# An early table from five groups instead of six, and three expert blocks interleaved with the last attention group

### What is the reference?

```python
x: (16, 128, 128)   ctx: (16, 77, 128)     # B x L x D, B x S x D
def xattn(c, s):                            # c = layernorm(x), s = ctx
    c2s = softmax((c Wq_c + bq_c)(s Wk_s + bk_s)^T * scale) (s Wv_s + bv_s)
    s2c = softmax((s Wq_s + bq_s)(c Wk_c + bk_c)^T * scale) (c Wv_c + bv_c)
    s2c = interp_linear(s2c, 128)           # 77 -> 128 rows
    gate = sigmoid([c2s, s2c] Wg^T + bg)
    return gate * c2s + (1 - gate) * s2c
def ffn(xt):                                # xt = layernorm(x).reshape(2048, 128)
    top_v, top_i = top_k(xt gate_w^T + gate_b, 2)          # 8 experts
    act = (xt w0[e]^T + b0[e]) * silu(xt w1[e]^T + b1[e])  # hidden 256
    return sum over the two choices of softmax(top_v) * (act w2[e]^T + b2[e])
x = x + tanh(g_xattn) * xattn(layernorm(x), ctx)
x = x + tanh(g_ffn) * ffn(layernorm(x))
```

### Which lines change?

`EARLY_G` goes from 6 to 5. The early table's steps go from round 11 to round 9 and use bank 0 instead of bank 3. The loops of rounds end after round 10 (`NG + 3` rounds); the last group's remaining steps are written out behind them, with F1 of blocks 0 to 2, F4, F5 and F6 of block 0 between them, and 12 idle products are left of those of rounds 11 and 12. SP loads the 12 early blocks together, writes all pads itself (ScalarE wrote four), and loads the weights of 12 blocks ahead of its wait for the later table. The load of the Silu table moves into round 9. The group counts (`Rcount`) are made one round earlier, and the three steps of the later table one block later.

```diff
...
 NBLK = 2 * T // L + E - 1
-EARLY_G = 6
+EARLY_G = 5
 K = 12
...
 REST = NBLK - K
-AHEAD = 6
+AHEAD = 4
 NW = 6
...
             sp.wait_ge(s_scat, 16 * 2 * G * EARLY_G)
-            for j in range(8):
+            for j in range(K):
                 load_block(j)
...
                 load_weights(j)
+            for e in range(4, E):
+                write_pad(e)
             for j in range(8, K):
-                load_block(j)
-            for j in range(8, 10):
                 load_weights(j)
...
             sp.wait_ge(s_scat2, 16 * 2 * G * (NG - EARLY_G))
-            for j in range(K, 10 + AHEAD):
+            for j in range(K, K + 4):
                 load_block(j)
...
-            for j in range(10, NBLK):
-                stage(load_block, j + AHEAD)
+            for j in range(K, NBLK):
                 load_weights(j)
+                stage(load_block, j + 4)
                 if j == NBLK - 8:
...
-            for i in range(13):
+            for i in range(NG + 3):
                 step(B7, i - 3)
                 step(B2, i - 2)
+                once(act.preload_act_table, i == NG + 1, ACT.Silu)
                 step(A4, 2 * i - 2)
...
-            act.preload_act_table(ACT.Silu)
-            act.wait_ge(s_padm, 1)
-            write_pad = pad_writer(act, mybir.EngineType.Activation)
...
-            for k in range(-3, NBLK):
+            last = NG - 1
+            Wth(last - 1)
+            F2(0)
+            D5(last)
+            Dcp(last)
+            F2(1)
+            F5(0)
+            F2(2)
+            Wth(last)
+            for k in range(0, NBLK):
                 stage(F5, k + 1)
                 stage(F2, k + 3)
-                once(write_pad, 0 <= k < 4, k + 4)
...
                 dve.wait_ge(s_ecnt, 1)
-                link(dve.tensor_scalar(full_i[:, :], bank[3][0:E, 0:1], 1.0 / L, -0.498, ALU.mult, ALU.add))
+                link(dve.tensor_scalar(full_i[:, :], bank[0][0:E, 0:1], 1.0 / L, -0.498, ALU.mult, ALU.add))
                 dve.tensor_scalar(full[:, :], full_i[:, :], cst[0:E, C_LIST:C_LIST + 1], None, ALU.subtract).then_inc(s_etabv, 1)
...
-            for i in range(13):
-                once(early_experts, i == EARLY_G + 5)
+            for i in range(NG + 3):
                 once(LSt, i == 0, 0)
...
                 step(Rpos, i - 5)
-                once(early_rows, i == EARLY_G + 5)
+                once(early_counts, i == EARLY_G + 4)
                 step(Dap, i - 4)
-                step(Rcount, i - 5)
                 step(C3a, i - 3)
...
                 step(C3c, i - 3)
+                once(early_experts, i == EARLY_G + 4)
                 once(LSt, i == 0, 1)
...
                 step(C5, i - 3)
+                once(early_rows, i == EARLY_G + 4)
                 step(Wgap, i - 4)
...
                 step(Rboth, i - 4)
+                step(Rcount, i - 4)
                 step(Rlate, i - 4)
...
                 once(Lnb, i == 0, 1)
-                once(early_counts, i == EARLY_G + 4)
                 step(Rplace, i - 4)
...
-            table_counts()
             dve.wait_ge(s_b2, 16)
...
-            for k in range(0, NBLK + 2):
+            last = NG - 1
+            Rpos(last - 1)
+            Dap(last)
+            Rlog(last)
+            Rmax(last)
+            Ridx(last)
+            Wgap(last)
+            Roh(last)
+            Rboth(last)
+            Rcount(last)
+            Rlate(last)
+            Rdest(last)
+            F6(0)
+            Rplace(last)
+            Wrows(last)
+            Rpos(last)
+            table_counts()
+            for k in range(1, NBLK + 2):
                 stage(load_expert, k - 1)
...
                 stage(F10b, k - 2)
-                once(table_experts, k == 0)
-                once(table_rows, k == 2)
-                once(table_ends, k == 4)
+                once(table_experts, k == 1)
+                once(table_rows, k == 3)
+                once(table_ends, k == 5)
...
                 pe.wait_ge(s_cntg, EARLY_G)
-                pe.wait_ge(s_ptc, NG)
-                pe.matmul(bank[3][0:E, 0:1], hot[:, EARLY_G, G, :], one16[:, 0:1], start=True, stop=True).then_inc(s_ecnt, 1)
+                pe.wait_ge(s_tT, NG)
+                pe.matmul(bank[0][0:E, 0:1], hot[:, EARLY_G, G, :], one16[:, 0:1], start=True, stop=True).then_inc(s_ecnt, 1)
...
-            for i in range(13):
+            for i in range(NG + 3):
                 once(fold_gate, i == 2)
-                once(early_count_products, i == EARLY_G + 5)
-                once(idle_products, i >= NG + 3, 24, 0)
+                once(early_count_products, i == EARLY_G + 4)
                 step(R2, i - 5)
-                once(early_sums, i == EARLY_G + 5)
-                once(early_table_products, i == EARLY_G + 5)
-                once(idle_products, i == NG + 3, 12, 0)
                 step(C1a, i - 3)
+                once(early_sums, i == EARLY_G + 4)
                 step(A3, 2 * i - 1)
...
                 step(C4, i - 3)
+                once(early_table_products, i == EARLY_G + 4)
                 step(A1, i)
...
-            pe.wait_ge(s_cntg, NG)
-            pe.wait_ge(s_rkr, NG)
-            pe.matmul(bank[1][0:E, 0:1], hot[:, NG, G, :], one16[:, 0:1], start=True, stop=True)
-            pe.matmul(bank[1][0:1, 8:8 + E], one16[:, 0:1], hot[:, NG, G, :], start=True, stop=True).then_inc(s_cnt, 1)
             pe.wait_ge(s_etable, 1)
...
-            for k in range(-3, NBLK + 1):
+            def counts():
+                pe.wait_ge(s_cntg, NG)
+                pe.wait_ge(s_rkr, NG)
+                pe.matmul(bank[1][0:E, 0:1], hot[:, NG, G, :], one16[:, 0:1], start=True, stop=True)
+                pe.matmul(bank[1][0:1, 8:8 + E], one16[:, 0:1], hot[:, NG, G, :], start=True, stop=True).then_inc(s_cnt, 1)
+            last = NG - 1
+            idle_products(12, 2)
+            R2(last - 1)
+            F1(0)
+            D4(last)
+            F1(1)
+            D6(last)
+            F4(0)
+            F1(2)
+            R2(last)
+            counts()
+            for k in range(0, NBLK + 1):
                 stage(F4, k + 1)
...
                 stage(F1, k + 3)
-                once(sums, k == -1)
-                once(table_products, k == 1)
+                once(sums, k == 0)
+                once(table_products, k == 2)
                 stage(load_expert, k)
```

More of the change, by code:

```diff
@@ L803, in early_experts @@
                 dve.wait_ge(s_etabv, 1)
-                dve.tensor_scalar(taken[:, 0:1], bank[3][0:E, 1:2], float(K), None, ALU.min)
-                link(dve.tensor_tensor(taken[:, 1:2], bank[3][0:E, 1:2], full[:, :], ALU.subtract))
+                dve.tensor_scalar(taken[:, 0:1], bank[0][0:E, 1:2], float(K), None, ALU.min)
+                link(dve.tensor_tensor(taken[:, 1:2], bank[0][0:E, 1:2], full[:, :], ALU.subtract))
                 dve.scalar_tensor_tensor(taken[:, 2:3], taken[:, 1:2], float(K), taken[:, 0:1], ALU.min, ALU.subtract)
@@ L810, in early_rows @@
                 dve.wait_ge(s_etab, 2)
-                link(dve.tensor_copy(es_e[:, :, :].rearrange("p a j -> p (a j)"), bank[3][0:1, 16:16 + 2 * K]))
+                link(dve.tensor_copy(es_e[:, :, :].rearrange("p a j -> p (a j)"), bank[0][0:1, 16:16 + 2 * K]))
                 dve.tensor_scalar(e_i[:, 0:K], es_e[:, 0, :], E - 1.0, None, ALU.min)
@@ L1090, in early_count_products @@
                 pe.wait_ge(s_cntg, EARLY_G)
-                pe.wait_ge(s_ptc, NG)
-                pe.matmul(bank[3][0:E, 0:1], hot[:, EARLY_G, G, :], one16[:, 0:1], start=True, stop=True).then_inc(s_ecnt, 1)
+                pe.wait_ge(s_tT, NG)
+                pe.matmul(bank[0][0:E, 0:1], hot[:, EARLY_G, G, :], one16[:, 0:1], start=True, stop=True).then_inc(s_ecnt, 1)
             def early_sums():
                 pe.wait_ge(s_etabv, 1)
-                pe.matmul(bank[3][0:E, 1:2], cst[0:E, C_UT:C_UT + E], full[:, :], start=True, stop=True).then_inc(s_etab, 1)
+                pe.matmul(bank[0][0:E, 1:2], cst[0:E, C_UT:C_UT + E], full[:, :], start=True, stop=True).then_inc(s_etab, 1)
             def early_table_products():
                 pe.wait_ge(s_etabv, 2)
-                pe.matmul(bank[3][0:1, 16:16 + K], ones[0:E, 0:1], cmp_e[:, :], start=True, stop=True)
-                pe.matmul(bank[3][0:1, 16 + K:16 + 2 * K], taken[:, 2:3], cmp_e[:, :], start=True, stop=True).then_inc(s_etab, 1)
+                pe.matmul(bank[0][0:1, 16:16 + K], ones[0:E, 0:1], cmp_e[:, :], start=True, stop=True)
+                pe.matmul(bank[0][0:1, 16 + K:16 + 2 * K], taken[:, 2:3], cmp_e[:, :], start=True, stop=True).then_inc(s_etab, 1)
             def sums():
```

### What did one profiled run look like?

How to read it: one execution, slowest core, us unless ns; L and a number is a source line. 1 busy time by engine, 2 the same in 40 slices (tenths; PEclk the granted TensorE clock), 3 DMA queues, 4 the chain that set the end, 5 groups by cost and what they waited for, 6 DMA issues and landing times.

```text
span 164.0 us, 3873 instructions
## 1 busy us (share of the span) xinstructions
PE 131.6 (80%) x1088; PEld 121.2 (74%) x1088; DVE 105.4 (64%) x510; ACT 89.9 (55%) x290; POOL 82.1 (50%) x95
## 2 busy tenths in 40 slices
PE   7977999989889987695749999399999999994000
PEld 7967998968768766484649989289999999993000
DVE  0824756899999998874505586247766677666451
ACT  3356698879687765401314566167667776761000
POOL 6230301027867787786372246426666676667300
PEclk9999999999999999959675999999999999999555
DMA  4999500001110121112985683799989979716486
GB/s 154 321 299 379 140 2 4 0 0 47 35 56 33 38 65 35 33 65 33 364 241 148 170 209 100 209 288 303 306 267 299 276 210 299 221 59 210 157 289 194
DMA packets 23066, 26.87 MB, mean 164 GB/s; under 512 B 3142, under 2 KB 15638, under 8 KB 22790
## 3 DMA queue, kind: packets, MB, share of 16 engines
q1 hardware_dynamic: 19766, 21.39, 44.1%
q0 software_dynamic: 2272, 4.72, 8.3%
q10 hardware_dynamic: 1008, 0.52, 1.1%
HBM read 19.84 MB, written 6.78 MB: 162 GB/s over the span
## 4 chain that ended last, share of the span: by engine, by line
PE 35%; issue 16%; POOL 16%; DMA 12%; DVE 9%; SPq 5%; ACT 4%; DVEq 0%; POOLq 0%; ACTq 0%
POOL y_rows L438 10%; PE bank L1168 7%; PE bank L945 6%; POOL xs_lists L411 5%; DMA y_rows<-yb,xb 3%; DMA yin<-y_rows 2%; DMA xs_lists<-pad 2%; DMA wb<-in_w 2%; DMA xb<-xs_lists 2%; PE bank L1022 2%; SPq L319 2%; PE bank L1179 2%; PE bank L1000 2%; PE bank L997 2%; PE bank L1024 2%
## 5 line engine op out<-in xcount | busy, mean ns | idle before, releaser
L438 POOL DMA_INDIRECT y_rows<-yb,xb x39 | 37.3, 957 | 29.2 <-DVE yb L916 16.3
L1168 PE MATMUL bank<-xT,wb 128*128 128x128 f32 x312 | 44.3, 288 | 3.4 <-DMA wb<-in_w 3.1
L1168 PEld LDWEIGHTS bank<-xT,wb 128*128 128x128 f32 x312 | 40.4, 202 | 4.2 <-DMA wb<-in_w 3.6
L411 POOL DMA_INDIRECT xs_lists<-rows,pos x32 | 32.0, 1001 | 14.8 <-issue 10.5
L575 ACT ACTIVATE sl<-bank,wb 128x128 f32<-128x128 f32 x78 | 28.7, 368 | 17.5 <-PE bank L1168 14.3
L904 DVE SCALAR_TENSOR_TENSOR aT<-bank,wb,sl 128x128 f32<-128x128 f32 x78 | 23.6, 343 | 5.9 <-ACT sl L575 5.8
L912 DVE TENSOR_TENSOR yr<-bank,b_B 128x128 f32<-128x128 f32 x39 | 11.3, 291 | 20.8 <-PE bank L1179 19.9
L1179 PE MATMUL bank<-w_f,aT 128*128 x156 | 23.8, 276 | 0.5 <-DVE aT L904 0.5
L1179 PEld LDWEIGHTS bank<-w_f,aT 128*128 128x128 f32 x156 | 20.6, 193 | 0.7 <-issue 0.7
L570 ACT ACTIVATE xT<-bank 128x128 f32<-128x128 f32 x39 | 10.8, 277 | 10.8 <-PE bank L1157 10.8
L945 PE MATMUL bank<-one 128*128 128x128 bf16 x168 | 15.2, 269 | 1.0 <-POOL one L384 1.0
(11 more groups left out here) (175 smaller groups left out, 252.9 us busy)
## 6 DMA issues: line engine op xcount, KB each, us to landing
wb<-in_w SPq DMA_DIRECT2D x39, 258.0 KB, 3.6
xb<-xs_lists SPq DMA_DIRECT2D x39, 66.0 KB, 3.1
w_f<-in_w SPq DMA_DIRECT2D x1, 1024.0 KB, 9.9
yin<-y_rows SPq DMA_DIRECT2D x1, 1024.0 KB, 5.5
yin<-y_rows SPq DMA_DIRECT2D x4, 256.0 KB, 4.1
out<-x_res SPq DMA_DIRECT2D x4, 256.0 KB, 2.6
y_rows<-yb,xb POOLq DMA_INDIRECT x39, 3.4
x_res<-in_x SPq DMA_DIRECT2D x1, 512.0 KB, 6.5
```

The source lines that it names most:

```text
L411: pool.indirect_dma_start(xs, bass.IndirectOffsetOnAxis(ap=pos[:, g, k, j:j + 1], axis=0), rows[:, G * g + j, k, :], None).then_inc(s_scat ...
L438: pool.indirect_dma_start(ys, bass.IndirectOffsetOnAxis(ap=xb[:, j, D:D + 1].bitcast(I32), axis=0), yb[:, j, :], None).then_inc(s_land[j % ...
L1168: ins = pe.matmul(h_bank(j, h)[:, n * 128:n * 128 + 128], w, xT[:, j % 2, :], start=True, stop=True)
```

### How long did it take before?

| | before |
|---|---|
| time, median of 3 runs | 165.78 us (165.46 to 165.92) |
| profiled execution: its own time, its span | 165.77 us, 164.0 us |
| PE (TensorE) busy | 131.6 us, 80% |
| DVE (VectorE) busy | 105.4 us, 64% |
| ACT (ScalarE) busy | 89.9 us, 55% |
| POOL (GpSimd) busy | 82.1 us, 50% |
| DMA, mean rate over the span | 164 GB/s |
| first layer of the blocks (L1168): PE busy, idle before it | 44.3 us, 3.4 us |
| transfers to landing: weights of a block, rows of a block | 3.6 us, 3.1 us |

### Did it help?

The kernel now needs 3.2% less time.

| | before | after |
|---|---|---|
| time, median | 165.74 us | 160.33 us (159.44 to 161.41, 4 runs) |
| ratio to before, with its 95% interval | | 0.9678 [0.9603, 0.9753] |
| profiled execution: its own time, its span | 165.77 us, 164.0 us | 161.41 us, 159.4 us |
| first layer of the blocks: idle time of PE before it | 3.4 us | 0.0 us |

The change gives 3.2%, 5.4 us, where 8.5 us were forecast. Some executions of a kernel take up to 3% longer than its others; the ratios leave these out, the medians and ranges in the experiments contain them.

The account below looks back on a forecast made before the run. TensorE was taken to set the pace from 84 us, its start set by a serial chain through the early table. Gains of 7 + 3 = 10 us at most, less 1.5, gave 8.5 us, so 157.3 us, range 154.5 to 161.5 us.

Parts of the forecast that it names:

- less 1.5 us: Deduction for the table's steps in the attention rounds and block 12's waits on the last groups' scatters: 1.5 us.
- the first term: Block 0's first layer starts near 77.7 us instead of 84.83 us; this 7 us gain carries to block 3.
- the second term: At 105.53 us, TensorE's 2.82 us wait for block 10's weights closes, giving about 3 us back.
- the time at which the early table is ready: Table moved two rounds up, before group 5's one-hots: ready at about 67 us instead of 75.4 us.
- the time from the finished table to the landing of block 0: Table ready at about 67 us, then group 4's scatters and the weights in front; block 0 lands at about 74.5 us.
- The first three blocks start slowly as before: Same slow start expected at the first blocks: 1.93 us for eight products, 1.16 us once it is over.
- the strongest way to a slower kernel: TensorE stays slow through the first twelve blocks: nine more cost 10.8 us, about 168 us; chance of slower 0.06.
- The tail: The end of the kernel, claimed to stay as it was.

### Why the forecast came out as it did

**The direction and the range were right; the shares of the two terms were not.** 157.3 us were forecast from two terms: 7 us from an earlier first block, 3 us from a hole closed in front of block 10, less 1.5 us. The time was 160.33 us. In the profiled execution the first term measured 0.35 us, at the start of block 3. Nearly all that was gained came from the second term, and that the sum still fell into the range, 1.2 us from its upper end, owes something to luck.

**The main cause of the measured gain is the order of SP's queue.** Before, the weights of blocks 10 and 11 were issued behind SP's wait for the pads, from 102.40 us on, and TensorE waited 2.82 and 0.33 us for them. After, the weights of twelve blocks are issued ahead of that wait, by 97.75 us, and the first layer of the blocks has 0.0 us of idle time before it on the page. With that order alone on the kernel before, the time was 161.89 us, a ratio of 0.970 [0.961, 0.979]; the whole change measured 0.968 [0.960, 0.975]. With everything but that order it was 0.996 [0.987, 1.005], and the hole was back at 3.03 us. The forecast had this mechanism right and its size a little low: from the first layer of block 9 to that of block 12 TensorE now takes 4.35 us instead of 8.03, which is 3.7 of the 4.6 us by which the profiled span is shorter. The parts of the new order (weights ahead, pads on one queue, twelve blocks together) were not tried one by one; the waits that are gone are waits for weights.

**The step that failed is the time at which the early table is ready, about 67 us: the move of the Silu table's load was put at nothing.** It was ready at 70.74 us. The forecast priced the table's own steps, which VectorE gained in round 9, at some 1.5 us and left out that load, which the same diff moves into round 9. It held ScalarE for 1.28 us ahead of a tanh that VectorE waits for, TensorE waited 1.88 us for VectorE, and its granted clock fell to 0.50, 1.2 GHz, from 66 to 72 us. With the load put behind the rounds and nothing else changed, TensorE's wait was 0.62 us, the clock stayed at 1.00, the table was ready at 67.04 us, block 3 started at 86.48 us instead of 91.46 us, and the time was 157.06 us (0.9455 [0.935, 0.956]). So the forecast's 67 us was right for a kernel without that load in its way, and the early start is worth about 5 us then: 157.06 us against 161.89 us for SP's order alone, on the same chip. That this kernel lies so near the forecast time is in part luck: block 3 starts 5.3 us earlier than before and not 7, and the closed hole gives 3.7 us and not 3.

With the load in round 9, what is left of the early start differs from one execution to the next: block 3 started 0.35 and 0.55 us earlier than before in two traces of the changed kernel, and 1.8 us earlier in the trace without SP's new order, where the table was ready at 69.86 us.

**Most of what the load cost came through the clock.** The delay of the table is 3.70 us (70.74 against 67.04). The early sums, products that the table needs, come 1.35 us later (63.56 against 62.21 us), about the length of the load; the other 2.35 us lie between the sums and the table (7.18 against 4.83 us), where the products run at half rate. With the load left in round 9 and sixteen idle products in TensorE's wait, the sums came no earlier (63.88 us), but the clock stayed at 1.00, the table was ready at 68.70 us, 4.82 us behind the sums, and the kernel took 158.81 us (158.32 to 160.23) against 161.14 us (159.91 to 161.59) for the changed kernel on the same chip.

The Trainium skill, "ScalarE: Activation LUTs", section "What ACT_TABLE_LOAD costs", gives about 1283 ns for a load and about 1380 ns more for a drain. The trace agrees with the first (1.28 us); the second does not show: the load starts 0.02 us after the end of the last exponential's row, and the tanh starts 0.01 us after the load. Here the measurement decides, and the load cost ScalarE 1.3 us. The Trainium skill, "TensorE: Matmul & The Clock Gate", section "What's actually happening", says that the clock follows how busy the engine has been recently; the two runs just compared agree: 0.50 behind an empty wait of 1.88 us, and 1.00 where the sixteen products left 1.00 us of it.

**A smaller miss: the time from the finished table to the landing of block 0.** 7.5 us were forecast; the kernel before took 8.2 us (75.42 to 83.64 us), the changed one 10.4 us, and the one with the load behind the rounds 9.1 us (67.04 to 76.17). Block 0's own transfer took 3.67 us before, 5.72 us and 4.32 us in the other two. Four and three scatters of groups 5 and 6 start while that transfer runs in these two, two of group 7 in the kernel before; that they are the reason was not tried.

**What held.** The first three blocks start slowly as before: eight products in 2.05 us, at a clock of 0.50 (84 to 88 us), and 1.06 us from block 3 on. What was named as the strongest way to a slower kernel, a half clock through twelve blocks, did not come. The tail is as it was: from the last scatter of results that counts (144.59 us) to the end of the span 14.8 us, before 15.2 us.

### What carries over to other kernels?

Price every line of a diff in the round where it lands, not only the lines that the diff is named for: a one-line move of a table load undid most of an early start worth about 5 us. When a short stall falls on an engine that feeds TensorE, look at the granted clock behind it; the slow products after the stall can cost more than the stall. And before a serial chain is shortened, look for an in-order queue with a wait in front of transfers that don't need it: putting those ahead gave, by itself, as much as the whole change here (0.970 against 0.968).

### What did the runs show of the hardware that was not expected?

- A load of 1.28 us delayed the table by 3.70 us, 2.35 us of it at TensorE's lower clock.
- Holes of nearly the same length ended differently. Before, TensorE waited 2.82 us at block 10, and the granted clock stayed at 1.00 (100 to 108 us); without SP's new order it waited 3.03 us, and the clock from 104 to 108 us was 0.67. This is one trace of each; the reason stays open.
- The changed kernel's own times lie up to 2 us apart on one chip (159.44 to 161.41, and 159.91 to 161.59 us); with the load behind the rounds they are lower, but a spread of about 2 us is left (156.54 to 158.77 us).
